# Tile 1's transfers on ScalarE's queue, behind an activation on a constant

## The chip, the core and the metric
The kernel runs on one core of one Trainium2 chip. The metric is the device time of one execution in microseconds; the kernel before was run three times, and its median is 115.12 us (114.97 to 115.27).

## What is computed
A small network on two sets of features, in float32:

```python
wh = clip(white_features @ W_ft.T, 0, 1)      # (512, 5120) @ (5120, 256)
bh = clip(black_features @ W_ft.T, 0, 1)
x = concatenate([wh, bh], axis=1)             # (512, 512)
x = relu(x @ W1.T + b1)                       # 32 columns
x = relu(x @ W2.T + b2)                       # 32 columns
y = (x @ W3.T + b3) * side_to_move[:, None]
```

Nearly all of the work is the first two products, over 5120 input features.

## The kernel before
The host lays W_ft, white and black side by side, transposed, as `packed`: 5120 rows of 256 + 512 + 512 = 1280 columns (`ROW`). A tile is 128 of these rows, 640 KB; there are 40 tiles (`KT`). Float32 products are made from values that are each split in a rounded part `high` and a remainder `low`: ACT makes `high` from `raw` (`split_high`, L284), DVE makes `low = raw - high` (`split_low`, L330), and PE adds three products, high x high, high x low and low x high, in PSUM banks `acc`. A product of 512 columns is one instruction.

`raw` is a ring of 12 tiles (`RAW_RING`), `high` and `low` are rings of 8 (`RING`). The string `PAIRS` says for each pair of tiles how it is multiplied: "C" and "D" take 12 products a tile (in "D", a DMA of GpSimd's queue that adds takes part of DVE's work off, L268), "S" saves one product in eight by sums that DVE forms (`make_sums`, L333 to L369), ACT and DVE split (L310, L399: `sums_high`, `sums_low`) and PE uses (`seven`, L526). The last pair ends in `grouped` (L570), then come clips and the small layers.

The start is finer. Tiles 0 and 1 (`EARLY`) are each brought in by two transfers (`ARRIVALS`): columns 0 to 511 (the weights and the first half of white, 256 KB) and columns 512 to 1279 (the second half of white, and black, 384 KB). Each transfer has a semaphore of its own (`piece_loaded`). Work on tiles 0 and 1 is cut into four pieces (`PIECES`): weights, white's first half, white's second half, black. On tiles 0 to 3 (`FINE`) DVE rounds the weights itself (L377). `tile_in_pieces` (L495) is PE's order for them: for each piece of features high x high, low x high, high x low, for both halves of the weights.

Each engine works through its own list in order. SP's list is: four transfers for tiles 0 and 1 (L231), ten for tiles 2 to 11 (L233), then tiles 12 on, each after the wait that DVE's `low_ready` has reached the tile whose place it takes (L237, L241). ACT's list begins with the waits for pieces and `split_high`; it issues no transfer. The load of ACT's function table is put in by the compiler ahead of ACT's first activation and has its line, L284. DVE's begins with setting `zeros`; PE's with seven products of zeros (L475, L477).

Of the kernel before, what the change touches and what calls it, by code (L numbers as in the profile page):

```python
# [15 lines left out]
P = 128  # L16
# [45 lines left out]
ARRIVALS = [[slice(0, H + BATCH // 2), slice(H + BATCH // 2, ROW)]] * EARLY  # L62
# [19 lines left out]
def split_through(t):  # L82

    if t < RING:
        return sum(len(p) for p in PIECES[:t + 1])
    return t + 1 + EXTRA
# [7 lines left out]
def columns(t):  # L94

    return SINGLES if PAIRS[t // 2] == "S" and t % 2 == 0 else WHOLE


def transferred(t):
    return PAIRS[t // 2] == "D"  # L100


def transfers_through(t):

    return sum(transferred(i) for i in range(t + 1))


def feature_net_kernel(
# [15 lines left out]
    ACT = mybir.ActivationFunctionType  # L124
# [5 lines left out]
    packed_v = packed.rearrange("(t p) n -> p t n", p=P)  # L130

    ctx = ExitStack()
    with ctx:
        def sb(name, shape, dt=f32):
            return ctx.enter_context(nc.sbuf_tensor(name, shape, dt))
# [4 lines left out]
        def sem(name):  # L140
            return ctx.enter_context(nc.semaphore(name))

        raw_flat = sb("raw", [P, RAW_RING * ROW])
        raw = raw_flat[:, :].rearrange("p (s n) -> p s n", s=RAW_RING)
# [16 lines left out]
        b2_row = sb("b2_row", [1, QUARTERS, L])  # L161
        b3_row = sb("b3_row", [1, QUARTERS, 1])
        ones_row = sb("ones_row", [1, QUARTER])
        stm_sb = sb("stm_sb", [QUARTERS, QUARTER])
        l1_sb = sb("l1_sb", [P, QUARTER])
        l2_sb = sb("l2_sb", [P, QUARTER])
# [14 lines left out]
        piece_loaded = [[sem(f"piece_loaded{t}_{i}") for i in range(len(a))] for t, a in enumerate(ARRIVALS)]  # L181
        raw_loaded = [sem(f"raw_loaded{s}") for s in range(RAW_RING)]
        high_ready = sem("high_ready")
        weights_rounded = sem("weights_rounded")
        low_ready = sem("low_ready")
        tile_used = sem("tile_used")
        negated = sem("negated")
# [24 lines left out]
        def loaded(t):  # L212

            turn, s = divmod(t, RAW_RING)
            return (turn if s < len(ARRIVALS) else turn + 1) * 16
# [10 lines left out]

        @block.sync
        def _(sync):
            for s, arrivals in enumerate(ARRIVALS):
                for i, cols in enumerate(arrivals):  # L230
                    sync.dma_start(raw[:, s, cols], packed_v[:, s, cols]).then_inc(piece_loaded[s][i], 16)  # L231
            for s in range(len(ARRIVALS), RAW_RING):
                sync.dma_start(raw[:, s, :], packed_v[:, s, :]).then_inc(raw_loaded[s], 16)  # L233
            for t in range(RAW_RING, KT):

                first_sums = t - RAW_RING == 2 * SEVENS[0]
                sync.wait_ge(low_ready, split_through(t - RAW_RING + first_sums))  # L237
                if transferred(t - RAW_RING):

                    sync.wait_ge(negated, transfers_through(t - RAW_RING))  # L240
                sync.dma_start(raw[:, t % RAW_RING, :], packed_v[:, t, :]).then_inc(raw_loaded[t % RAW_RING], 16)  # L241

            sync.wait_ge(row_done, 1)
            sync.dma_start(out, out_sb[:, :]).then_inc(out_stored, 16)
            sync.wait_ge(out_stored, 16)
# [35 lines left out]
        @block.scalar  # L281
        def _(act):
            def split_high(t, cols):
                nc.scalar.activation(high[:, t % RING, cols], raw[:, t % RAW_RING, cols],  # L284
                                     ACT.Copy).then_inc(high_ready, 1)

            for s in range(RING):
                for i, cols in enumerate(PIECES[s]):
                    if s < FINE and i == 0:
                        continue  # L290
                    act.wait_ge(piece_loaded[s][COMES_IN[s][i]] if s < len(ARRIVALS) else raw_loaded[s], 16)
                    split_high(s, cols)
            def split_pair(p):
                for t in (2 * p, 2 * p + 1):
                    act.wait_ge(raw_loaded[t % RAW_RING], loaded(t))

                    act.wait_ge(tile_used, t - RING + 1)
                    if transferred(t):
                        nc.scalar.activation(low[:, t % RING, BOTH], raw[:, t % RAW_RING, BOTH], ACT.Copy,  # L299
                                             scale=-1.0).then_inc(negated, 1)  # L300
                    split_high(t, columns(t))

            def split_sums(k):
                b = k % SUM_BUFS
                if k >= SUM_BUFS:

                    act.wait_ge(tile_used, 2 * SEVENS[k - SUM_BUFS] + 2)
                for cols, made in zip(SUM_PARTS, PART_MADE):
                    act.wait_ge(sum_made, k * SUM_STEPS + made)
                    nc.scalar.activation(sums_high[:, b, cols], sums[:, cols],  # L310
                                         ACT.Copy).then_inc(sums_high_ready, 1)

            for p in range(RING // 2, KT // 2):

                if PAIRS[p] != "D" or PAIRS[p - 1] != "S":
                    split_pair(p)
                if PAIRS[p] == "S":
                    if PAIRS[p + 1] == "D":
                        split_pair(p + 1)
                    split_sums(SEVENS.index(p))  # L320


            act.wait_ge(tile_used, 2 * SEVENS[-1] + 1)
            nc.scalar.activation(shared[:, 1, :], p1[:, :], ACT.Copy).then_inc(p1_copied, 1)
# [335 lines left out]
```

## Time and profile before

| | before |
|---|---|
| time, median of 3 runs | 115.12 us |
| profiled execution, time | 115.1 us |
| profiled execution, span | 113.3 us |
| PE busy | 110.0 us |
| DVE busy | 103.0 us |
| ACT busy | 76.3 us |
| DMA | 31.63 MB, mean 279 GB/s |

The span runs from the first to the last instruction of the profiled execution. Busy times count instructions that compute; PE's are modelled and overlap. "SPq" is the queue of SP, where transfers are issued. Idle time of an engine is shown before the instruction that follows it, with what ended it. "raw<-packed" names what is written and what is read.

### The profile page before, as it was taken

The page shows a single profiled execution, that of the slowest core. Times are in us where ns is not written, and L with a number is a line of the kernel's source. Part 1 is how long each engine was busy: PE and PEld are TensorE (multiplying, and loading weights), DVE is VectorE, ACT ScalarE, POOL GpSimd, SP SyncE. Part 2 cuts the span into 40 slices and gives each one's busy share as a digit, 9 for nine tenths or more (in the row PEclk, how much of TensorE's full clock was granted, in tenths as well). Part 3 has the DMA queues.
Part 4 walks back from the last instruction along what each step waited for, and adds up shares of the span by engine and source line. Part 5 has one row for each costly group of instructions (what it writes and reads, how often), then busy time and mean ns, then how long its engine had stood idle before and what let it go on. Part 6 is the DMA issues. An engine that isn't in the chain of part 4 may idle for free.

```text
span 113.3 us, 1440 instructions
## 1 busy us (share of the span) xinstructions
PE 110.0 (97%) x519; PEld 88.8 (78%) x519; DVE 103.0 (91%) x137; ACT 76.3 (67%) x76; POOL 19.9 (18%) x34
## 2 busy tenths in 40 slices
PE   5999999999999999999999999999999999999992
PEld 2688888888888888888888888778888888777870
DVE  0569799999999999999999999999999999979862
ACT  4436787589889954999905999999905999400000
POOL 2000000000006800037200038238100033000600
PEclk9999999999999999999999999999999999999999
DMA  3999999999999999999999999999997009900000
GB/s 81 300 375 423 425 418 419 407 416 414 412 418 414 368 280 291 346 412 411 280 289 309 414 425 405 285 287 310 325 267 149 18 3 159 201 7 6 0 0 1
DMA packets 8014, 31.63 MB, mean 279 GB/s; under 512 B 1328, under 2 KB 1336, under 8 KB 8008
## 3 DMA queue, kind: packets, MB, share of 16 engines
q1 hardware_dynamic: 6056, 26.22, 58.3%
q0 software_dynamic: 1952, 5.33, 24.3%
q8 instruction: 4, 0.07, 0.2%
q14 instruction: 2, 0.02, 0.0%
HBM read 31.54 MB, written 0.00 MB: 278 GB/s over the span
## 4 chain that ended last, share of the span: by engine, by line
PE 97%; DVE 1%; issue 0%
PE acc L481 49%; PE p L522 7%; PE p L524 7%; PE p L523 7%; PE acc L523 5%; PE acc L524 5%; PE acc L522 5%; PE acc L576 4%; PE acc L477 2%; PE p L475 1%; PE p L576 1%; PE p L589 1%; PE p L622 0%; PE p L596 0%; PE p L627 0%
## 5 line engine op out<-in xcount | busy, mean ns | idle before, releaser
L284 ACT ACTIVATE high<-raw 128x1280 fp32r<-128x1280 f32 (+3 forms) x46 | 44.6, 1001 | 8.1 <-DMA raw<-packed 7.8
L330 DVE TENSOR_TENSOR low<-raw,high 128x1280 fp32r<-128x1280 f32 (+3 forms) x36 | 32.9, 949 | 2.6 <-ACT high L284 2.0
L310 ACT ACTIVATE sums_high<-sums 128x1280 fp32r<-128x1280 f32 x18 | 22.4, 1269 | 12.3 <-DVE sums L357 11.1
L399 DVE TENSOR_TENSOR sums_low<-sums,sums_high 128x1280 fp32r<-128x1280 f32 x18 | 26.0, 1482 | 0.0
L481 PE MATMUL acc<-high 128*128 128x512 f32 (+1 forms) x84 | 25.5, 385 | 0.0
L481 PE MATMUL acc<-high,low 128*128 128x512 f32 (+1 forms) x84 | 25.2, 382 | 0.0
L481 PE MATMUL acc<-low,high 128*128 128x512 f32 (+1 forms) x84 | 25.1, 380 | 0.0
L268 POOL DMA_DIRECT2D low<-packed x10 | 9.1, 907 | 76.2 <-ACT low L299 76.2
L481 PEld LDWEIGHTS acc<-high 128*128 128x128 f32 x84 | 15.6, 191 | 3.7 <-DVE high L377 0.7
L481 PEld LDWEIGHTS acc<-high,low 128*128 128x128 f32 x84 | 15.7, 191 | 3.0
L481 PEld LDWEIGHTS acc<-low,high 128*128 128x128 f32 x84 | 15.7, 191 | 3.0
L349 DVE TENSOR_TENSOR sums<-raw 128x1024 f32<-128x1024 f32 x9 | 11.0, 1220 | 0.1
L522 PE MATMUL p<-sums_high 128*128 128x512 f32 x27 | 10.8, 399 | 0.0
L299 ACT ACTIVATE low<-raw 128x1024 fp32r<-128x1024 f32 x10 | 10.5, 1046 | 0.3 <-DMA raw<-packed 0.3
L524 PE MATMUL p<-sums_high,sums_low 128*128 128x512 f32 x27 | 10.5, 390 | 0.0
L523 PE MATMUL p<-sums_low,sums_high 128*128 128x512 f32 x27 | 10.5, 390 | 0.0
L340 DVE TENSOR_TENSOR sums<-raw,sums 128x512 f32<-128x512 f32 (+1 forms) x18 | 8.0, 483 | 0.0
L340 DVE TENSOR_TENSOR sums<-sums,raw 128x512 f32<-128x512 f32 (+1 forms) x18 | 8.0, 483 | 0.0
L522 PEld LDWEIGHTS p<-sums_high 128*128 128x128 f32 x27 | 5.1, 188 | 1.9 <-DVE sums_low L399 1.0
L524 PEld LDWEIGHTS p<-sums_high,sums_low 128*128 128x128 f32 x27 | 5.1, 188 | 1.1
L523 PEld LDWEIGHTS p<-sums_low,sums_high 128*128 128x128 f32 x27 | 5.1, 188 | 0.9
L409 DVE TENSOR_TENSOR low<-raw,high 128x2560 fp32r<-128x2560 f32 x2 | 5.6, 2820 | 0.0
(83 smaller groups left out, 122.5 us busy)
## 6 DMA issues: line engine op xcount, KB each, us to landing
raw<-packed SPq DMA_DIRECT2D x38, 640.0 KB, 17.1
low<-packed POOLq DMA_DIRECT2D x10, 512.0 KB, 10.2
raw<-packed SPq DMA_DIRECT2D x2, 384.0 KB, 4.6
raw<-packed SPq DMA_DIRECT2D x2, 256.0 KB, 3.5
w_sb<-w1t POOLq DMA_DIRECT2D x1, 64.0 KB, 11.4
w_diag<-w2t POOLq DMA_DIRECT2D x4, 4.0 KB, 10.4
w_diag<-w3t POOLq DMA_DIRECT2D x4, 0.1 KB, 10.3
b_col<-b POOLq DMA_DIRECT2D x4, 0.1 KB, 10.3
```

Source lines behind the costliest of these rows:

```text
L268: gpsimd.dma_start(low[:, t % RING, BOTH], packed_v[:, t, BOTH], accum_op=ALU.add).then_inc(raw_added[t % RING], 16)
L284: nc.scalar.activation(high[:, t % RING, cols], raw[:, t % RAW_RING, cols], ACT.Copy).then_inc(high_ready, 1)
L299: nc.scalar.activation(low[:, t % RING, BOTH], raw[:, t % RAW_RING, BOTH], ACT.Copy, scale=-1.0).then_inc(negated, 1)
L310: nc.scalar.activation(sums_high[:, b, cols], sums[:, cols], ACT.Copy).then_inc(sums_high_ready, 1)
L330: nc.vector.tensor_tensor(low[:, s, cols], raw[:, t % RAW_RING, cols], high[:, s, cols].bitcast(f32), ALU.subtract).then_inc(low_ready, 1)
L340: nc.vector.tensor_tensor(dst, in0, in1, op).then_inc(sum_made, 1)
L349: nc.vector.tensor_tensor(t13, raw[:, u:u + 2, BLACK], raw[:, u, BOTH].rearrange("p (i n) -> p i n", i=2), ALU.subtract).then_inc(sum_made, 1)
L399: nc.vector.tensor_tensor(sums_low[:, b, cols], sums[:, cols], sums_high[:, b, cols].bitcast(f32), ALU.subtract).then_inc(sums_low_ready, 1)
L481: return nc.tensor.matmul(acc[side * HB + hb][:, cols], w[:, s, hb * P:(hb + 1) * P], x[:, s, start + cols.start:start + cols.stop], start ...
L522: nc.tensor.matmul(to[:, :], w_high, x_high, start=first, stop=False)
L523: nc.tensor.matmul(to[:, :], w_high, x_low, start=False, stop=False)
L524: return nc.tensor.matmul(to[:, :], w_low, x_high, start=False, stop=stop)
```

## The change
The transfers of tile 1 leave SP's list. ACT's list gets three things at its head: an activation (a copy) of a constant column to a new 128x1 tensor `woken`, a wait for that activation (`table_loaded`), and the two transfers of tile 1, with the same columns and semaphores as before. SP fetches tile 0 and goes on with tile 2. Nothing else is touched.

```diff
--- before.py
+++ after.py
@@ -161,6 +161,7 @@
         b2_row = sb("b2_row", [1, QUARTERS, L])
         b3_row = sb("b3_row", [1, QUARTERS, 1])
         ones_row = sb("ones_row", [1, QUARTER])
+        woken = sb("woken", [P, 1])
         stm_sb = sb("stm_sb", [QUARTERS, QUARTER])
         l1_sb = sb("l1_sb", [P, QUARTER])
         l2_sb = sb("l2_sb", [P, QUARTER])
@@ -182,6 +183,7 @@
         raw_loaded = [sem(f"raw_loaded{s}") for s in range(RAW_RING)]
         high_ready = sem("high_ready")
         weights_rounded = sem("weights_rounded")
+        table_loaded = sem("table_loaded")
         low_ready = sem("low_ready")
         tile_used = sem("tile_used")
         negated = sem("negated")
@@ -226,9 +228,8 @@
 
         @block.sync
         def _(sync):
-            for s, arrivals in enumerate(ARRIVALS):
-                for i, cols in enumerate(arrivals):
-                    sync.dma_start(raw[:, s, cols], packed_v[:, s, cols]).then_inc(piece_loaded[s][i], 16)
+            for i, cols in enumerate(ARRIVALS[0]):
+                sync.dma_start(raw[:, 0, cols], packed_v[:, 0, cols]).then_inc(piece_loaded[0][i], 16)
             for s in range(len(ARRIVALS), RAW_RING):
                 sync.dma_start(raw[:, s, :], packed_v[:, s, :]).then_inc(raw_loaded[s], 16)
             for t in range(RAW_RING, KT):
@@ -283,6 +284,13 @@
             def split_high(t, cols):
                 nc.scalar.activation(high[:, t % RING, cols], raw[:, t % RAW_RING, cols],
                                      ACT.Copy).then_inc(high_ready, 1)
+
+
+            nc.scalar.activation(woken[:, :], nc.const_aps.tensor(0.0, [P, 1]), ACT.Copy).then_inc(table_loaded, 1)
+
+            act.wait_ge(table_loaded, 1)
+            for i, cols in enumerate(ARRIVALS[1]):
+                act.dma_start(raw[:, 1, cols], packed_v[:, 1, cols]).then_inc(piece_loaded[1][i], 16)
 
             for s in range(RING):
                 for i, cols in enumerate(PIECES[s]):
```

## Rows read from the trace of the kernel before

**Rows 1.** The page: busy us, share of the span and instructions; shares of the last chain.
```profile
PE 110.0 (97%) x519; PEld 88.8 (78%) x519; DVE 103.0 (91%) x137; ACT 76.3 (67%) x76; POOL 19.9 (18%) x34
...
PE 97%; DVE 1%; issue 0%
```

**Rows 2.** ACT in order of time: start us, us, line, operation, [idle before <-what ended it].
```profile
0.73 1.28 ACT L284 ACT_TABLE_LOAD   x1 [0.73 <-PEq L651]
3.61 0.42 ACT L284 ACTIVATE high<-raw 128x256 fp32r<-128x256 f32 x1 [1.60 <-DMA raw<-packed]
4.68 0.94 ACT L284 ACTIVATE high<-raw 128x256 fp32r<-128x256 f32 x2 [0.65 <-DMA raw<-packed]
...
7.87 0.94 ACT L284 ACTIVATE high<-raw 128x256 fp32r<-128x256 f32 x2 [1.58 <-DMA raw<-packed]
9.41 1.16 ACT L284 ACTIVATE high<-raw 128x512 fp32r<-128x512 f32 x2 [0.60 <-DMA raw<-packed]
10.97 1.15 ACT L284 ACTIVATE high<-raw 128x512 fp32r<-128x512 f32 x2 [0.41 <-DMA raw<-packed]
12.56 1.28 ACT L284 ACTIVATE high<-raw 128x1280 fp32r<-128x1280 f32 x1 [0.43 <-DMA raw<-packed]
```

**Rows 3.** DVE in order of time, 3.5 to 20 us.
```profile
8.32 1.21 DVE L330 TENSOR_TENSOR low<-raw,high 128x256 fp32r<-128x256 f32 x2 [0.98 <-ACT high L284]
...
13.87 6.24 DVE L330 TENSOR_TENSOR low<-raw,high 128x1280 fp32r<-128x1280 f32 x4 [0.60 <-ACT high L284]
```

**Rows 4.** One window of DVE: busy, granted clock, DMA share, GB/s.
```profile
13.87:101.14 87.27, 86.90 (x101) 1.00 0.94 312
```

**Rows 5.** PE in order of time, 3.2 to 9.3 us.
```profile
2.87 1.49 PE L477 MATMUL acc<-zeros 128*128 128x512 bf16 x3
4.17 0.77 PE L481 MATMUL acc<-high 128*128 128x256 f32 x2
...
8.06 0.40 PE L481 MATMUL acc<-low,high 128*128 128x256 f32 x2
8.34 0.51 PE L481 MATMUL acc<-high 128*128 128x256 f32 x2
8.69 0.40 PE L481 MATMUL acc<-high,low 128*128 128x256 f32 x2
8.92 0.40 PE L481 MATMUL acc<-low,high 128*128 128x256 f32 x2
```

**Rows 6.** PE in order of time, near 74 and 99 us.
```profile
73.80 0.50 PE L522 MATMUL p<-sums_high 128*128 128x512 f32 x1
74.14 0.39 PE L523 MATMUL p<-sums_low,sums_high 128*128 128x512 f32 x1
...
98.89 0.39 PE L524 MATMUL acc<-high,low 128*128 128x512 f32 x1
99.19 0.50 PE L522 MATMUL p<-sums_high 128*128 128x512 f32 x1
99.53 0.39 PE L523 MATMUL p<-sums_low,sums_high 128*128 128x512 f32 x1
```

**Rows 7.** SP's queue in order of time: issues of transfers.
```profile
0.74 1.82 SPq L231 DMA_DIRECT2D raw<-packed  x4
2.60 5.88 SPq L233 DMA_DIRECT2D raw<-packed  x10
```

**Rows 8.** DMA share in tenths, 0 to 4 us in 40 slices of 0.1 us.
```profile
DMA  0000000000000000057971256899999999989998
```

**Rows 9.** Windows: us, busy PE PEld DVE ACT POOL, granted clock, DMA share, GB/s.
```profile
4.40:6.60 2.20, 2.20 (x14) 2.16 (x15) 1.65 (x5) 1.35 (x3) 0.00 (x0) 1.00 0.98 259
6.60:13.00 6.40, 6.40 (x34) 5.44 (x34) 5.25 (x12) 3.69 (x7) 0.00 (x0) 1.00 1.02 415
```

**Rows 10.** DMA queues from 43 to 44 us: packets, MB, share of 16 engines.
```profile
q0 software_dynamic: 32, 0.13, 65.4%
q1 hardware_dynamic: 32, 0.16, 41.0%
```

## The prediction

> **What bounds the kernel now.** I read the page first: how busy each engine is, and the chain that ended last. TensorE (PE) makes up 97% of the chain and is busy for 110.0 of 113.3 us, but VectorE (DVE) is close behind with 103.0 us [rows 1]. Two engines are nearly full, so a change at the start has to be followed through both.
>
> Then the instructions in order of time, engine by engine, to see where each is tied to the transfers. Tile 0's two pieces let ScalarE (ACT) start at 3.61 and 4.68 us, tile 1's last piece at 7.87, tile 2 at 9.41, tile 3 at 10.97, tile 4 at 12.56; a DMA ended the idle time ahead of each [rows 2]. DVE stood idle 0.98 us ahead of its part of tile 1's last piece (8.32) and 0.60 ahead of tile 4 (13.87) [rows 3]; from there to 101.14 it is busy for 86.90 of 87.27 us [rows 4]. PE starts real work at 4.17 us, and meets one gap in the early tiles: the group at 8.34 us starts 0.28 us after the last start time listed before it, where two products of that size take 0.24 (from 8.69 to 8.92 it is 0.23), and the next group follows 0.35 later [rows 5]. That is the stall on tile 1's last piece, 0.04 + 0.11 = about 0.15 us, and all that an earlier tile 1 could give PE directly.
>
> Later PE waits for DVE's `sums_low` in two places. The product at 73.80 is followed after 0.34 us and not 0.23 (its weight load came late: 0.11 lost), and from 98.89 to 99.53 there are 0.64 us for two products worth 0.45 (0.19 lost) [rows 6]. So PE can run up to 0.11 + 0.19 = 0.30 us late without moving the end, as long as DVE isn't late. With p the delay of PE at tile 1, and d the delay of DVE at the point where it becomes full, the end moves by the larger of p - 0.30 and d.
>
> **The change part by part.**
>
> *The table load* is at 0.73 us for 1.28 us now and stays there: it comes ahead of ACT's first activation in either kernel, and ACT has nothing else to do until 3.61 [rows 2]. This part gains nothing. The added activation has 128x1 elements. Rows of 256 and 1280 columns take 0.42 and 1.28 us [rows 2], so the part that doesn't scale is 0.42 - 256 x (1.28 - 0.42) / 1024 = about 0.20 us. It ends near 2.2, and with the semaphore ACT can issue from 2.25 us.
>
> *Tile 1's two transfers on ACT.* SP issues four transfers in 1.82 us from 0.74 on, 0.46 each [rows 7]. By that rate ACT issues from 2.25 to about 3.2 us, ahead of its first piece at 3.61. SP issued the same two at about 1.66 and 2.12. So tile 1 is issued about 0.6 us later than before, not earlier. Between SP's first issue at 0.74 and the first packets at 1.7 to 1.8 us [rows 8] lies 1.0 us; tile 1's then start near 3.3.
>
> *SP moves up.* Tiles 2 to 11 are issued 2 x 0.46 = 0.93 us earlier each. But the DMA engines are full: their share is 0.98 from 4.4 to 6.6 us and 1.02 from there to 13 us, at 415 GB/s [rows 9]. Earlier issue brings no byte more; it decides which bytes come first. SP's later issues wait for DVE's `low_ready`; ten tiles are queued ahead of the first of them, which hides d under 10 x 1.55 us of transfers.
>
> *What the two queues do to each other.* The trace has stretches where two queues are busy at once. Between 43 and 44 us the software queue moved 32 packets and the hardware queue 32 [rows 10], one for one, though a row of the one is 4 KB and of the other 5 KB. So I take one packet of each queue in turn. Tile 1 has 16 rows on each of 16 DMA engines (8 of 2 KB, 8 of 3 KB). From 3.3 us they alternate with the next 16 on SP's queue: 8 of tile 0's second piece (its first hasn't landed yet, it does by 3.61) and 8 of tile 2. So tile 1's last piece, which had 1280 KB up to and with it, now has 1920 KB: it takes the place that tile 2 had and reaches ACT at 9.41 in place of 7.87 us: p = 1.54 us. Tile 0's second piece shares with tile 1's first, 256 KB more before it is through, 0.6 us at 415 GB/s: it comes at 5.3 in place of 4.68. PE turns to it at 5.48, and ACT's pass and the semaphore take 0.45, so there is a stall of 0.3 us that is contained in the longer one at tile 1. Tiles 3 and 4 come as before, as the bytes up to them are the same.
>
> *DVE's share.* Its part of tile 1's last piece starts at 8.32 + 1.54 = 9.86. The idle 0.60 ahead of tile 4 takes up some of that, and so do 0.09 each ahead of tiles 5, 6 and 7: tiles come 1.59 apart (10.97 to 12.56) [rows 2], and four passes that follow them take 6.24 us [rows 3], so one pass takes 6.24 - 3 x 1.59 = 1.5. d = 1.54 - 0.60 - 0.27 = 0.67 us.
>
> *Sum.* The end moves by max(1.54 - 0.30, 0.67) = +1.24 us: the span from 113.3 to 114.5, and with the 1.8 us around it in the profiled execution (115.1) 116.34. That execution stands at the median (115.12), so I say 116.35 us.
>
> *Where I chose.* From 4.4 to 6.6 us the transfers run at 259 GB/s where 415 follow, at nearly the same share [rows 9]. Nothing in the trace names the cause. It costs (1 - 259/415) x 2.2 = 0.83 us. I let it stand. If it went away wholly, all later landings come 0.83 sooner: p = 0.71, d below zero, end +0.41. At the other end, if ACT's queue starts once tile 0 is through (a first issue on ACT is nowhere in the trace), tile 1 alternates with tiles 2 and 3 alone and lands where tile 3 did, 10.97: p = 3.10, d = 2.23, end +2.8. If the queues shared by bytes and not packets, tile 1's 640 KB would be done with 640 KB of SP's, 256 KB fewer than by packets, 0.6 us sooner: p = 0.9, end +0.6; favoured further, it ends near zero.
>
> The Trainium skill, "DMA: Bandwidth & Descriptors", section "Issuing engines are not separate DMA queues", says that transfers started by several engines run on the same DMA engines and interleave, so that a second issuer saves only issue time. The full share agrees. By that rule alone nothing would be gained here and, order apart, the end would stay at 115.1.
>
> **The rivals.**
> (a) *Forecast*: shared by packets, the slow patch stays: 116.35, own range 115.9 to 116.9; chance 0.50.
> (b) *Tile 1 comes later still*, because ACT can't issue at 2.25 us. For it: after the table load ends at 2.01 ACT shows nothing until 3.61, so the trace can't exclude that the engine is held. If held to 3.4 us, its first packets come near 4.6, when tile 0 is through: +2.8 us, 117.9. Against: nothing in the trace shows ACT held. Chance 0.12.
> The Trainium skill, "ScalarE: Activation LUTs", section "What ACT_TABLE_LOAD costs", has 1.28 us for the load, as this trace has, and a drain of about 1.38 us beside it. No run here shows the drain; by it this rival holds.
> (c) *The cost is taken up*: less of the slow patch, or sharing kinder to tile 1; with p from 0.3 to 0.6 the 0.30 us of PE's later waits cover all or most: 115.1 to 115.5. Against: 32 to 32 packets. Chance 0.22.
> (d) *Faster*: the slow patch comes from one queue that holds everything, and a second one breaks it. Then tile 1's last piece lands before 7.87, PE's 0.15 goes, and tiles 4 to 7 come up to 0.83 earlier, so DVE is ahead and the 0.30 goes too: -0.45 us, 114.65. It decides where tile 1 lands before 7.87 and DVE gains over 0.2; with one alone the gain is below what can be measured. For it: SP's issues stretch in that patch too, ten take 5.88 us where 0.46 each were 4.6 [rows 7]. Against: the sharing by packets. Chance 0.10.
> (e) *The change doesn't do what it says*: ACT's queue gets its turn so that all lands as before: 115.1; chance 0.06.
> A price that I don't add: PE stands still 1.5 us near 8 us. Its products of 512 columns start 0.43 us apart before 4.17 us (the 1.2 GHz level) and 0.23 later (2.4 GHz) [rows 5, 6]. Should the stall bring the lower level back for 3 us, that is 1.5 us more; it lies inside (b)'s end.
>
> **How the numbers follow.** About 0.3% (0.35 us) is what a measurement of this kernel can tell from no change. Slower by more: (a), (b) and 0.04 of (c), 0.66. Within: the rest of (c), and (e), 0.24. Faster: (d), 0.10. The range from 114.9 to 117.5 leaves out half of (d), half of (b) and the tails of (a).
>
> **What would show it.** The table load still at 0.73; two issues on ACT's queue near 2.3 and 2.7 us; ACT's start on tile 0's second piece at 5.3 and on tile 1's last piece at 9.4; PE idle for about 1.5 us before 9.9; DVE's part of tile 7 at 19.3 in place of 18.6; no wait of PE for `sums_low` at 73 or 99 us. I am wrong if tile 1's last piece is at ACT before 8.3, if the stretch from 4.4 us on runs at 415 GB/s, or if DVE and not PE ends up setting the end.

## The result and the profile after

The changed kernel takes 121.69 us (121.53 to 122.19, 6 runs) against 114.92 for the kernel before: ratio 1.060, 95% interval 1.058 to 1.062. Slower was right. The size was not: 116.35 us was forecast, with 117.5 as the upper end, and the loss is 6.8 us where I had 1.24. Of some kernels below a few executions lie more than 1.5% above the fastest, and the ratios leave these out.

The page of the changed kernel first: busy times, the granted clock in 40 slices, queues, and the shares of the last chain. The lines for the kernel before are [rows 1].

```profile
PE 112.7 (94%) x519; PEld 91.2 (76%) x519; DVE 102.8 (86%) x137; ACT 75.9 (63%) x77; POOL 19.9 (17%) x34
...
PEclk9999558999999999999999999999999999999999
...
q10 hardware_dynamic: 288, 0.66, 1.4%
...
PE 87%; DMA 8%; ACT 2%; DVE 0%; ACTq 0%; issue 0%
PE acc L489 45%; DMA raw<-packed 8%; PE p L531 7%; PE p L530 7%; PE p L532 7%; PE acc L531 5%; PE acc L530 5%; PE acc L532 5%; PE acc L584 3%; PE p L584 1%; ACT L289 1%; PE p L597 1%; PE p L630 0%; ACT high L285 0%; PE p L604 0%; PE p L635 0%
```

Two things are new: a transfer of `raw` holds 8% of the chain where PE held 97%, and the clock is at half in two or three slices. q10 is ACT's queue, tile 1's 0.66 MB.

ACT in order of time, for [rows 2]:

```profile
0.74 1.28 ACT L289 ACT_TABLE_LOAD   x1 [0.74 <-PEq L659]
2.03 0.20 ACT L289 ACTIVATE woken<-const-float32-0.0 128x1 f32<-128x1 f32 x1
2.26 0.86 ACTq L293 DMA_DIRECT2D raw<-packed  x2
3.53 0.42 ACT L285 ACTIVATE high<-raw 128x256 fp32r<-128x256 f32 x1 [1.29 <-DMA raw<-packed]
4.71 0.94 ACT L285 ACTIVATE high<-raw 128x256 fp32r<-128x256 f32 x2 [0.76 <-DMA raw<-packed]
9.77 0.42 ACT L285 ACTIVATE high<-raw 128x256 fp32r<-128x256 f32 x1 [4.13 <-DMA raw<-packed]
12.32 4.18 ACT L285 ACTIVATE high<-raw 128x256 fp32r<-128x256 f32 x7 [2.14 <-DMA raw<-packed]
```

The load, the 0.20 us activation and the issues from 2.26 us stand where they were put. Tile 0's second piece comes at 4.71, undisturbed. But tile 1's first piece reaches ACT at 9.77 and its last at 12.32 us; before, that last piece was there at 7.87.

PE in order of time, for [rows 5], and four windows (us, busy PE PEld DVE ACT POOL, granted clock, DMA share, GB/s), for [rows 9]:

```profile
6.95 0.62 PE L489 MATMUL acc<-low,high 128*128 128x512 f32 x2
10.33 0.47 PE L489 MATMUL acc<-high 128*128 128x256 f32 x2 [2.77 <-ACT high L285]
10.64 0.44 PE L489 MATMUL acc<-high,low 128*128 128x256 f32 x2
10.92 0.49 PE L489 MATMUL acc<-low,high 128*128 128x256 f32 x2
12.79 0.80 PE L489 MATMUL acc<-high 128*128 128x256 f32 x2 [1.38 <-ACT high L285]
13.39 0.63 PE L489 MATMUL acc<-high,low 128*128 128x256 f32 x2
```

```profile
4.40:6.60 2.20, 2.20 (x15) 2.11 (x15) 1.33 (x3) 0.94 (x2) 0.00 (x0) 1.00 0.98 393
6.60:11.90 5.30, 2.05 (x11) 1.32 (x9) 1.05 (x3) 0.42 (x1) 0.00 (x0) 1.00 1.03 410
11.90:18.70 6.80, 5.91 (x17) 4.94 (x18) 5.76 (x11) 6.38 (x9) 0.00 (x0) 0.50 1.02 421
18.70:24.00 5.30, 5.30 (x25) 4.37 (x24) 5.30 (x6) 3.19 (x4) 0.00 (x0) 1.00 1.02 414
```

PE is through with tile 0 near 7.41 (6.95 and two products of 0.23) and waits until 10.33, then again from about 11.3 to 12.79. From 11.90 to 18.70 us the granted clock is 0.50, the 1.2 GHz level, and there two products of 256 columns take 0.42 us (13.39 to 13.81) where two take 0.24 at the 2.4 GHz level. The transfer engines are full throughout (0.98 to 1.03), at 393 GB/s even from 4.4 to 6.6 us. So no bytes are missing, but other bytes came first.

The account: 2.9 us and 1.5 us of waiting, and 5.9 us of PE's work at half speed, 2.95 lost, are 7.35. Off this go the 0.15 us that tile 1 cost before, some 0.17 by which PE finished tile 0 earlier (7.41 against 7.58), and the 0.30 of late waits: 6.7, and 6.8 were measured. The late waits are gone indeed: in the sums of waits PE no longer waits for `sums_low` at all, and DVE waits 3.6 us for PE near the end, once, before 108.5 us.

Where the new queue's packets are is the next view: DMA queues of the changed kernel (packets, MB, share of 16 engines), from 3.3 to 5.6 us, then from 5.7 to 7.5.

```profile
q1 hardware_dynamic: 236, 0.92, 100.5%
```

```profile
q1 hardware_dynamic: 123, 0.57, 78.4%
q10 hardware_dynamic: 71, 0.15, 21.7%
```

ACT's transfers were issued from 2.26 us on, and until 5.6 us not one of their packets ran. I had them from 3.3.

### The profile page after: what moved, and what is told of

Same layout as the page of the kernel before. It is cut to its first block, busy times and chain, and to the rows that moved or that the text cites. A ratio compares the mean times of both kernels' runs of the same rounds, so it can differ in the third digit from the quotient of the medians.

```text
span 120.1 us, 1441 instructions
## 1 busy us (share of the span) xinstructions
PE 112.7 (94%) x519; PEld 91.2 (76%) x519; DVE 102.8 (86%) x137; ACT 75.9 (63%) x77; POOL 19.9 (17%) x34
## 4 chain that ended last, share of the span: by engine, by line
PE 87%; DMA 8%; ACT 2%; DVE 0%; ACTq 0%; issue 0%
PE acc L489 45%; DMA raw<-packed 8%; PE p L531 7%; PE p L530 7%; PE p L532 7%; PE acc L531 5%; PE acc L530 5%; PE acc L532 5%; PE acc L584 3%; PE p L584 1%; ACT L289 1%; PE p L597 1%; PE p L630 0%; ACT high L285 0%; PE p L604 0%; PE p L635 0%
## 5 line engine op out<-in xcount | busy, mean ns | idle before, releaser
L285 ACT ACTIVATE high<-raw 128x1280 fp32r<-128x1280 f32 (+3 forms) x46 | 44.0, 998 | 9.8 <-DMA raw<-packed 8.7
L489 PE MATMUL acc<-high 128*128 128x512 f32 (+1 forms) x84 | 26.8, 401 | 4.1 <-ACT high L285 4.1
L489 PE MATMUL acc<-high,low 128*128 128x512 f32 (+1 forms) x84 | 26.3, 396 | 0.0
L489 PE MATMUL acc<-low,high 128*128 128x512 f32 (+1 forms) x84 | 25.9, 390 | 0.0
L489 PEld LDWEIGHTS acc<-high 128*128 128x128 f32 x84 | 16.3, 201 | 8.3 <-DVE high L385 3.8
L489 PEld LDWEIGHTS acc<-high,low 128*128 128x128 f32 x84 | 16.5, 201 | 3.2
L489 PEld LDWEIGHTS acc<-low,high 128*128 128x128 f32 x84 | 16.3, 198 | 3.3
L385 DVE CAST high<-raw 128x256 fp32r<-128x256 f32 x4 | 1.2, 290 | 5.8 <-DMA raw<-packed 5.8
```

Source lines behind the costliest of these rows:

```text
L489: return nc.tensor.matmul(acc[side * HB + hb][:, cols], w[:, s, hb * P:(hb + 1) * P], x[:, s, start + cols.start:start + cols.stop], start ...
```

## The theories

*Order of issue.* As I first put it, both queues are served about in the order in which their transfers were issued. When ACT issues at 2.26 us, SP has issued tiles 2 and 3 (1.66 and 2.12) and issues tile 4 at 2.60, ahead of ACT's second at 2.67. Bytes up to tile 1's last piece, tile 4 beside it, are then 3200 KB, the place that tile 4 had in the kernel before, 12.56 us.

*Late start.* ACT's queue needs 3.4 us from its first issue to its first packet, whatever else is queued.

*The clock.* Apart from that, the low clock follows from PE's idle time and has a price of its own.

## Experiments on the order

**e1, ACT issues first.**

```diff
-            nc.scalar.activation(woken[:, :], nc.const_aps.tensor(0.0, [P, 1]), ACT.Copy).then_inc(table_loaded, 1)
-
-            act.wait_ge(table_loaded, 1)
             for i, cols in enumerate(ARRIVALS[1]):
```

> The added activation and its wait are gone; ACT issues tile 1's two transfers as its first work, at about 0.75 and 1.2 us, beside SP's issues of tile 0 (0.74) and its second piece (1.19). In the changed kernel ACT's queue was issued to at 2.26 us and showed its first packet at 5.62. Order theory (the transfers of both queues are served about in the order in which they were issued, so tile 1 stood behind tiles 2 and 3): tile 1 is now issued ahead of tile 2, its first packet comes before 3 us, its last piece reaches ACT at 7 to 8 us, and the time is 115 us, within 0.5 of the kernel before. Late-start theory (ACT's queue takes 3.4 us from its first issue whatever else is queued): first packet at 4.1 us, last piece at 9.5 to 10.5 us, 117 to 118 us. The table load now comes after the two issues, at about 1.7 to 3.0 us, still ahead of tile 0's first piece at 3.5; if that is a cost, ACT's first activation starts after 3.6.

117.38 us, ratio 1.020 (1.016 to 1.023). ACT in order of time:

```profile
0.73 0.87 ACTq L290 DMA_DIRECT2D raw<-packed  x2
1.64 1.28 ACT L285 ACT_TABLE_LOAD   x1 [1.64 <-PEq L656]
4.54 0.42 ACT L285 ACTIVATE high<-raw 128x256 fp32r<-128x256 f32 x1 [1.62 <-DMA raw<-packed]
6.37 0.42 ACT L285 ACTIVATE high<-raw 128x256 fp32r<-128x256 f32 x1 [1.41 <-DMA raw<-packed]
```

Late start falls: all of tile 0 and tile 1 is there before 7 us. But the time that I gave to the order theory was missed. Sent off beside tile 1, tile 0 comes late itself, 4.54 and 6.37 us in place of 3.61 and 4.68. That cost I had not worked out. The granted clock fell as well in the profiled execution, behind two idle times of PE of 0.80 and 0.65 us:

```profile
7.50:9.00 1.50, 1.50 (x6) 1.23 (x5) 1.47 (x5) 1.50 (x5) 0.00 (x0) 0.51 1.00 416
```

Most of the loss isn't that, as the two executions with a mean granted clock of 1.000 and 0.998 still took 117.30 and 116.95 us.

**e2, SP holds before tile 2.**

```diff
                 sync.dma_start(raw[:, 0, cols], packed_v[:, 0, cols]).then_inc(piece_loaded[0][i], 16)
+            sync.wait_ge(piece_loaded[0][0], 16)
             for s in range(len(ARRIVALS), RAW_RING):
```

> One wait added to the changed kernel: SP issues tiles 2 on only when tile 0's first piece has landed (about 3.5 us); ACT issues tile 1 at 2.26 and 2.67 as before. Order theory: tile 1 stands right behind tile 0 again, its first packets come near 3.3 to 3.7 us, its last piece at ACT at 6.5 to 8 us, PE isn't held between tiles 0 and 1, no drop of the granted clock, 114.9 to 115.6 us. Late-start theory: the first packet of ACT's queue still comes at 5.6 us, the transfer engines show a gap between 4.4 and 5.6 us or tile 2 fills it, the last piece comes at 9 us or later, over 116.5 us.

115.89 us, ratio 1.008 (1.005 to 1.011), clock 1.00. With the same issues by ACT at 2.26 us as in the changed kernel, tile 1's last piece is at ACT at 7.16:

```profile
7.16 0.94 ACT L286 ACTIVATE high<-raw 128x256 fp32r<-128x256 f32 x2 [0.74 <-DMA raw<-packed]
9.92 1.15 ACT L286 ACTIVATE high<-raw 128x512 fp32r<-128x512 f32 x2 [1.82 <-DMA raw<-packed]
```

All but 1.0 of the 6.8 us is gone by one wait on another engine. The time is above the 115.6 that I had allowed. What is left may come from tile 2, which was held and reaches ACT at 9.92 instead of 9.41, but no run tests that.

**e3, ACT issues 1.03 us later.**

```diff
+            act.wait_ge(zeros_ready, 1)
+            for k in range(2):
+                nc.scalar.activation(sums[:, k * BATCH:(k + 1) * BATCH], zeros[:, :], ACT.Copy).then_inc(table_loaded, 1)
 
-            act.wait_ge(table_loaded, 1)
+            act.wait_ge(table_loaded, 3)
```

> Two activations of 512 zeros are put between the added activation and ACT's issues, 1.1 us in all: the issues move from 2.26 and 2.67 to about 3.4 and 3.8 us, where SP has issued two tiles more by then. Order theory: tile 1 comes behind two more tiles of 1.55 us each, so its first packet moves by 2.5 to 3.5 us (from 5.6 to 8.1 to 9.1) and its last piece from 12.3 to 14.5 to 16 us. Late-start theory: everything of ACT's queue moves by the 1.1 us of the issue: first packet at 6.7, last piece near 13.4 us.

122.66 us, one execution. Issues at 3.29 us; the pieces of tile 1 at ACT:

```profile
11.91 0.42 ACT L285 ACTIVATE high<-raw 128x256 fp32r<-128x256 f32 x1 [6.45 <-DMA raw<-packed]
14.48 0.94 ACT L285 ACTIVATE high<-raw 128x256 fp32r<-128x256 f32 x2 [2.15 <-DMA raw<-packed]
```

1.03 us later at the issue is 2.14 and 2.16 us later at the landing. Late start would have had 1.1 and falls. But strict order had 2.2 more tiles of 1.55 us, 3.4 us, and 14.5 to 16 was my range: 14.48 is just outside its low end, and the first packet came near 7.5 us where I had 8.1 to 9.1. How far the order reaches is read from the bytes moved until ACT's first packet: no packet of q10 in the changed kernel up to 5.6 us, none in e3 up to 7.5 (all of these are q1's):

```profile
DMA packets 437, 1.36 MB, mean 242 GB/s; under 512 B 44, under 2 KB 44, under 8 KB 437
```

```profile
DMA packets 478, 1.58 MB, mean 210 GB/s; under 512 B 42, under 2 KB 42, under 8 KB 478
```

SP had issued 1.97 MB before ACT's first issue in the changed kernel (tiles 0, 2, 3) and 3.28 MB in e3 (up to tile 5). So of what stands ahead only some 1.4 to 1.6 MB are moved first; whether bytes, packets or time set that bound isn't shown. From there the two queues share: from 7.5 to 9 us e3 has 45 packets of q10 beside 109 of q1.

**e6, one tile ahead.** SP issues tile 0 and tile 2, then holds.

```diff
             for s in range(len(ARRIVALS), RAW_RING):
+                if s == 3:
+                    sync.wait_ge(piece_loaded[0][0], 16)
                 sync.dma_start(raw[:, s, :], packed_v[:, s, :]).then_inc(raw_loaded[s], 16)
```

> The changed kernel, but SP issues only tile 0 and tile 2 and then holds until tile 0's first piece has landed (3.5 us); ACT's two issues at 2.26 and 2.67 are unchanged. Order theory: now one tile and not two or three stands ahead of tile 1 or alternates with it; first packet near 4 us, its last piece at ACT at 9 to 10 us (changed kernel 12.3, SP holding before tile 2 7.2), 117 to 118.5 us. If what decides is only that ACT's queue is slow beside a busy SP queue: tile 2 keeps SP's queue busy until 5.5 us, the first packet stays near 5.6 us and the last piece comes after 10.5 us.

116.91 us, ratio 1.018 (1.014 to 1.022). ACT's start on tile 1's last piece, and the queues from 3.6 to 5.3 us and from 5.6 to 7 us:

```profile
9.68 0.42 ACT L287 ACTIVATE high<-raw 128x256 fp32r<-128x256 f32 x1 [1.01 <-DMA raw<-packed]
```

```profile
q1 hardware_dynamic: 145, 0.62, 98.8%
```

```profile
q10 hardware_dynamic: 141, 0.31, 80.3%
q1 hardware_dynamic: 16, 0.06, 10.1%
```

The landing is as the order theory has it, and the time is just below its 117 to 118.5. Its first packet near 4 us is not: none ran before 5.3. These lines are the clearest reading of the case. Up to 5.3 us 1.20 MB are moved, tile 0 and most of tile 2, which was issued at 1.66, and no packet of tile 1, though that was issued at 2.26. Then tile 1 has 141 of 157 packets, though SP issued tile 3 at 3.59. Neither a slow queue of ACT nor one packet in turn gives both. The earlier issue goes first here, on whichever queue. But it isn't kept to the end. From 7 to 9 us tile 1 shares with what SP issued after it:

```profile
q1 hardware_dynamic: 96, 0.49, 61.6%
q10 hardware_dynamic: 135, 0.32, 41.0%
```

**e7, SP waits for the activation.** Both queues issue at the same times, 2.25 and 2.26 us, then 2.62 and 2.66.

```diff
+            sync.wait_ge(table_loaded, 1)
             for s in range(len(ARRIVALS), RAW_RING):
```

> The changed kernel, but SP issues tile 2 on when the added activation is done (2.24 us), so the two queues issue in turn: tile 1's first piece and tile 2 near 2.27, its second piece and tile 3 near 2.7 us. Order theory: tile 1's first piece has at most tile 2 beside it, its second piece tiles 2 and 3: first packet at 3.3 to 3.7 us, last piece at ACT at 8.5 to 10 us, 115.5 to 117.5 us. Late-start theory, already weak: 5.6 and 12.3 us as in the changed kernel.

Executions of 121.35, 121.35, 121.08 and 119.11 us, with a mean granted clock of 0.971 three times and 0.983 in the last. That the clock makes the difference isn't shown: the changed kernel took 121.65 us in an execution at 0.984. No ratio is given, and all four are above the 115.5 to 117.5 that I expected. Tile 1's pieces are at ACT at 9.10 and 11.77 us, later than the order theory's 8.5 to 10:

```profile
4.40:6.60 2.20, 2.20 (x16) 2.07 (x16) 1.32 (x3) 0.94 (x2) 0.00 (x0) 1.00 0.88 277
```

Two things are in that. 0.70 MB were moved up to 4.1 us without a packet of ACT's queue, tile 0 and little more, so it does start in its order (I had its first packet at 3.3 to 3.7 us). Then its pieces share with tiles 2 and 3, so 2560 KB count, the place of 10.97 us. That place comes from the kernel before, which had a slow patch too, 259 GB/s from 4.4 to 6.6 us. In e7 the patch is longer: up to 11.2 us it moved 3.06 MB and the kernel before 3.28. The 0.22 MB are 0.5 us at 415 GB/s, of the 0.8 us between 10.97 and 11.77; the rest stays open.

**e10, one queue in that order.** The kernel before, all on SP, with tile 1's pieces issued after tiles 3 and 4.

```diff
-            for s, arrivals in enumerate(ARRIVALS):
-                for i, cols in enumerate(arrivals):
-                    sync.dma_start(raw[:, s, cols], packed_v[:, s, cols]).then_inc(piece_loaded[s][i], 16)
+            for i, cols in enumerate(ARRIVALS[0]):
+                sync.dma_start(raw[:, 0, cols], packed_v[:, 0, cols]).then_inc(piece_loaded[0][i], 16)
             for s in range(len(ARRIVALS), RAW_RING):
                 sync.dma_start(raw[:, s, :], packed_v[:, s, :]).then_inc(raw_loaded[s], 16)
+                if s in (3, 4):
+                    cols = ARRIVALS[1][s - 3]
+                    sync.dma_start(raw[:, 1, cols], packed_v[:, 1, cols]).then_inc(piece_loaded[1][s - 3], 16)
```

> The kernel before, all transfers on SP and nothing on ACT's queue, but issued in the order that the changed kernel's two queues came to: tile 0's pieces, tiles 2 and 3, tile 1's first piece, tile 4, tile 1's last piece, tile 5 on. Order theory: what counts is the bytes issued ahead, not the queue. Tile 1's first piece has 2176 KB up to and with it and its last 3200 KB, the place of tile 4 in the kernel before: at ACT near 10.0 and 12.5 us (changed kernel 9.77 and 12.32), PE idle between tiles 0 and 1, the granted clock at half for some 7 us after it, 121 to 122.5 us. If the loss came from ACT's queue or its issue instructions themselves, tile 1 on one queue comes clearly sooner and the time is below 119 us.

Executions of 122.64, 120.06, 119.70 and 118.20 us; median 119.88, ratio 1.035 (1.028 to 1.042). The profiled one is the slowest of them:

```profile
11.08 0.42 ACT L286 ACTIVATE high<-raw 128x256 fp32r<-128x256 f32 x1 [5.63 <-DMA raw<-packed]
13.63 1.46 ACT L286 ACTIVATE high<-raw 128x256 fp32r<-128x256 f32 x3 [2.13 <-DMA raw<-packed]
```

No instruction of ACT's queue is left, and tile 1 comes as late as in the changed kernel, 1.3 us later even. A good part of the loss is there by the order alone, on one queue. The median missed my 121 to 122.5, and one execution is below the 119 that I had given to the rival. The mean granted clocks of the four are 0.972, 0.986, 0.984 and 0.996, in the order of the times above. The fastest, with hardly any low clock, is still 3.2 us above the kernel before; where tile 1 landed in it was not recorded.

The landings together, with the place that the bytes give (from the kernel before: 1280 KB 7.87 us, 1920 KB 9.41, 2560 KB 10.97, 3200 KB 12.56):

| kernel | issued before ACT's first issue | moved without a packet of ACT's | tiles up to and beside tile 1's last piece | place | at ACT | moved in all when tile 1 is through |
|---|---|---|---|---|---|---|
| before | all on SP | | 0, 1 | 7.87 | 7.87 | 1.76 MB |
| e2 | 0.66 MB | | 0, 1 | 7.87 | 7.16 | 1.50 MB |
| e6 | 1.31 MB | 1.20 MB | 0, 2, 1 | 9.41 | 9.68 | 2.48 MB |
| e7 | 0.66 MB | 0.70 MB | 0, 2, 3, 1 | 10.97 | 11.77 | 3.06 MB |
| changed kernel | 1.97 MB | 1.36 MB | 0, 2, 3, 4, 1 | 12.56 | 12.32 | 3.78 MB |
| e3 | 3.28 MB | 1.58 MB | 0, 2, 3, 4 or 5, 1 | 12.56 to 14.1 | 14.48 | 4.16 MB |
| e10 | all on SP | | 0, 2, 3, 4, 1 | 12.56 | 13.63 | 4.22 MB |

The last column is read at 7.5, 6.8, 9.1, 11.2, 11.6, 13.8 and 13.2 us, where tile 1's last packet ends; the next line is that of e10.

```profile
DMA packets 1204, 4.22 MB, mean 320 GB/s; under 512 B 124, under 2 KB 124, under 8 KB 1204
```

It is more than the whole tiles counted. In the kernel before 1.76 MB were moved where 1280 KB (1.31 MB) were counted, 0.45 MB more, and in e6, e7 and the changed kernel it is 0.44 to 0.51 MB more, so their places compare like with like. In e10 it is 0.94 MB more. The 0.44 MB between e10 and the changed kernel are 1.1 us at 415 GB/s, most of the 1.3 us by which e10 is the later. So even on one queue, rows issued behind a transfer run before its last ones; why is not shown.

So the picture that stands is in two steps. First comes what had been issued before, as far as some 1.4 to 1.6 MB. Then the rows of both queues share: from 7.5 to 9 us the changed kernel has 90 packets of ACT's queue beside 91 of SP's.

## Experiments on the clock and the activation

**e4, PE kept busy.** 12 and 5 products of zeros ahead of the waits for tile 1's pieces (the wait for its weights moves behind the first of them).

```diff
...
+                    if s == 1 and i < 2:
+                        for _ in range((12, 5)[i]):
+                            nc.tensor.matmul(p7[:, :], zeros[:, 0:P], zeros[:, :], start=True, stop=True)
                     pe.wait_ge(high_ready, rounded + i + 1)
```

> The changed kernel with 12 and 5 more products of zeros (into p7, as at the start) for PE while it waits for tile 1's first and last piece; the transfers are untouched. It measures what the drop of the granted clock (0.5 from 11.9 to 18.7 us in the changed kernel) cost by itself. If the idle time brought it: the clock stays at full from 5 us on, the stall stays (tile 1's last piece at ACT at 12.3 us), and the time falls by about 5.9 us x 1/2 = 3.0 us (PE worked at the low level from 12.8 to 18.7), to 118.7 us; of the 6.8 us some 3.9 remain. If the clock falls anyway, nothing changes: 121.7 us.

119.30 us, ratio 1.038 (1.034 to 1.041). Windows as above:

```profile
4.40:11.90 7.50, 7.32 (x41) 4.71 (x39) 2.38 (x6) 1.35 (x3) 0.00 (x0) 1.00 1.01 407
11.90:18.70 6.80, 6.47 (x32) 5.21 (x31) 5.99 (x11) 6.60 (x10) 0.00 (x0) 1.00 1.02 419
```

The last piece comes at 12.10 us, nearly as late, and the clock stays at 1.00. So PE's idle time brought the low clock, and it cost 121.69 - 119.30 = 2.4 us by medians (3.0 in the two profiled executions, 121.88 and 118.89, of which up to 0.2 is the last piece that came sooner). The late landing by itself is the other 4.4.

**e5, the activation only.** The kernel before with `woken` and ACT's wait, nothing moved.

```diff
+            nc.scalar.activation(woken[:, :], nc.const_aps.tensor(0.0, [P, 1]), ACT.Copy).then_inc(table_loaded, 1)
+
+            act.wait_ge(table_loaded, 1)
+
             for s in range(RING):
```

> The kernel before with the added activation and ACT's wait for it, and nothing moved: SP issues tile 1 as it did. All theories: the table load at 0.73 and the activation at 2.03 lie under the wait for tile 0 (3.5 us), so the time is that of the kernel before, 114.9 us within 0.3. If the slow patch of the transfers between 4.4 and 6.6 us (259 GB/s) belongs to this order of issue, it stands in this trace too; if it comes and goes from one execution to the next, it may be missing, and then tile 4 reaches ACT near 11.7 instead of 12.56 us.

114.95 us, ratio 1.000 (0.998 to 1.003). This part costs and gains nothing. The slow patch is in this trace as in that of the kernel before, 286 GB/s from 4.4 to 6.6 us.

## Two tries at a faster kernel

**e8, both issues at 1.16 us.** In place of the activation and its wait, ACT waits for the zeros.

```diff
-            nc.scalar.activation(woken[:, :], nc.const_aps.tensor(0.0, [P, 1]), ACT.Copy).then_inc(table_loaded, 1)
-
-            act.wait_ge(table_loaded, 1)
+            act.wait_ge(zeros_ready, 1)
```

> A version that might beat both: no added activation; ACT waits for the zeros (set by 1.13 us) and then issues tile 1, so at about 1.2 and 1.65 us, beside SP's tile 0 second piece (1.19) and tile 2 (1.66). Tile 0's first piece is then alone in front and lands at 3.5 us as in the kernel before (with both queues from 0.74 us it was at ACT at 4.54). Order theory: tile 0's second piece and tile 1's first alternate, so the former is at ACT near 5.3 us (before 4.68) and tile 1's last piece near 7.5 to 8.5; with the table load after the issues, until 3.4 us. 114.6 to 115.8 us: the earlier issue gains at most PE's 0.15 us and the 0.30 us of its late waits, and tile 0's second piece costs up to 0.3.

115.17 us, ratio 1.002 (1.000 to 1.004): not faster. Tile 0's second piece came at 5.34, tile 1's last at 8.54 us, just past the 8.5 expected.

**e9, only the first piece on ACT**, and tile 1's last piece on SP ahead of tile 2.

```diff
+            cols = ARRIVALS[1][1]
+            sync.dma_start(raw[:, 1, cols], packed_v[:, 1, cols]).then_inc(piece_loaded[1][1], 16)
             for s in range(len(ARRIVALS), RAW_RING):
...
-            for i, cols in enumerate(ARRIVALS[1]):
+            act.wait_ge(zeros_ready, 1)
+            for i, cols in enumerate(ARRIVALS[1][:1]):
```

> A second try at a version that beats both: ACT issues only tile 1's first piece, at 1.16 us (behind the wait for the zeros); SP issues tile 0 at 0.74 and 1.19, tile 1's last piece at 1.65, tile 2 at 2.1. So every transfer is issued one step of 0.46 us earlier than in the kernel before, and tile 2 stands behind tile 1 again. Order theory: tile 1's last piece has 1280 KB up to and with it as in the kernel before, at ACT at 7.2 to 7.9 us (8.54 with both pieces on ACT and tile 2 beside them); tile 0's second piece shares with tile 1's first and comes at 5.3 (before 4.68). The DMA engines are full from 2.5 us either way, so an earlier issue brings no bytes: 114.6 to 115.2 us, within 0.3% of the kernel before. If the earlier issue did help, DVE's part of tile 4 starts before 13.4 us and the time is 114.5 or less.

115.08 us, ratio 1.001 (0.999 to 1.003), no change. DVE's long stretch starts 1.14 us earlier (13.87 before):

```profile
12.73 6.99 DVE L338 TENSOR_TENSOR low<-raw,high 128x1280 fp32r<-128x1280 f32 x5
```

I had said that a start before 13.4 would bring 114.5 or less. It did not. Tile 0's second piece was 0.63 us later (5.31 against 4.68), and PE, which sets the end, started its products 0.30 us later (5.78 against 5.48). The four products from there took 0.98 us (5.78 to 6.76) and in the kernel before 0.48 (5.48 to 5.96). What slowed them isn't shown; the granted clock stands at 1.00. PE in e9, then in the kernel before:

```profile
5.78 0.80 PE L489 MATMUL acc<-high 128*128 128x256 f32 x2
6.76 0.40 PE L489 MATMUL acc<-low,high 128*128 128x256 f32 x2
11.20 0.62 PE L489 MATMUL acc<-high 128*128 128x512 f32 x2
```

```profile
5.48 0.40 PE L481 MATMUL acc<-high 128*128 128x256 f32 x2
5.96 0.40 PE L481 MATMUL acc<-low,high 128*128 128x256 f32 x2
10.55 0.62 PE L481 MATMUL acc<-high 128*128 128x512 f32 x2
```

With the 0.15 us of tile 1 gained, PE is at tile 2's products at 11.20 in place of 10.55 us, 0.65 later. The late waits take up 0.30 of it. That leaves 0.35, and the profiled executions differ by 0.24 (115.34 and 115.1), the medians by less than 0.1.

## Why the prediction was wrong

**The step that failed** is "What the two queues do to each other", in the sentence that from 3.3 us tile 1's rows alternate with the next 16 on SP's queue. Tile 2, issued at 1.66 us, went ahead of a transfer issued at 2.26 (1.36 MB moved first, and tiles 0 and 2 are 1.31), and tile 1's 16 rows alternated with tiles 3 and 4: two tiles more than the 1920 KB that I counted. The alternation was right, its start was not. I took the even count of packets [rows 10] from two queues that had long both been busy, and one of them was the software queue; it says how two waiting queues share, not what a newly issued transfer finds ahead of it. The issue times were all in my text, but I didn't put them in one list. p was 12.32 - 7.87 = 4.45 us where I had 1.54.

**The upper bound failed with it.** I let tile 1 alternate with tiles 2 and 3 at worst (10.97, +2.8 us), for a late ACT. It came behind tile 2 and alongside 3 and 4 with ACT on time.

**The low clock** I named and did not add, for a stall of 1.5 us. PE waited 2.9 us and then 1.5, and fell to the lower level. In e6 it waited 1.0 us (7.81 to 8.82) and kept the upper one, but in e1 it fell after 0.80 and 0.65 us, so these runs give no length of wait that is safe. Its price was 2.4 us by medians, not 1.5, for 6.8 us at the lower level in place of 3.

**Right:** the table load and the activation (0.20 us, at 2.03), the two issues near 2.3 and 2.7, full transfer engines, no byte gained by SP's earlier issues, PE and not DVE at the end, and the 0.30 us that PE's late waits take up. e6 tests the rest of the sum: there the last piece comes at 9.68 us, near the 9.41 of the forecast. The working then gives 1.81 - 0.30 = +1.5 us, and +2.0 were measured (116.91 against 114.89), +1.4 in the profiled execution (116.47 against 115.1). The way from the landing to the end was sound; the landing was not.

**Wrong in small:** tile 0's second piece was to come at 5.3 and came at 4.71, for the same reason: tile 1 didn't stand beside it. The slow patch that I let stand was absent (393 GB/s), which made the landing better, not worse.

**The rivals.** (b) had the right sign and the wrong cause. ACT wasn't held: the activation starts at 2.03 us, right behind the load, and the issues follow at 2.26. The drain of 1.38 us that the Trainium skill, "ScalarE: Activation LUTs", section "What ACT_TABLE_LOAD costs", puts beside the load isn't seen between the load and what follows it here, and here the measurement decides. (c), (d) and (e) needed a landing that was earlier, equal or at most 0.6 us later. The rule in the Trainium skill, "DMA: Bandwidth & Descriptors", section "Issuing engines are not separate DMA queues", that transfers of several issuers interleave on the same engines agrees with the full share (0.98 to 1.03), but e6 shows that they need not interleave evenly from the start.

## What to carry to other kernels

When transfers move to another issuing engine, write the issue times of all queues in one list: what was issued earlier came first here, on either queue, for up to 1.4 to 1.6 MB, and 1.03 us of a later issue cost 2.15 us at the landing (e3, one execution). A second queue brought nothing where the transfer engines were full (e8, e9). It only changed the order, and the order has to be kept by waits. Price a PE stall with its clock: of the 6.8 us here some 2.4 came from the clock after the stall, and work on zeros took them back.

## What I had not expected of the hardware

That two hardware queues keep the order of issue at first: in e6 145 packets of SP's queue alone, the rest of tile 0 and tile 2, with tile 1 issued behind them, then 141 of 157 for tile 1 with tile 3 issued behind that. It reached over some 1.4 to 1.6 MB in the changed kernel and e3 and no further, and tile 3, issued ahead of tile 1 in the changed kernel, had to share. Whether it is kept where the transfers are turned into packets or in the transfer engines no run here shows.

The stretch near 5 us ran at 259, 286, 295, 244 and 277 GB/s in the kernel before, e5, e6, e3 and e7, and at 393 and 413 in the changed kernel and e8, at an engine share of 0.82 to 1.04. It followed neither the number of queues (e10, with all on SP, has 354) nor the place of tile 1, and its cause stays open.
